# Edge stages of a graph-attention layer: groups of 128 edges with a sum and an add each, in place of 256

## The chip, the cores and the metric

One core of a Trainium2 chip runs the whole program. The metric is the device time of one execution in microseconds (us); less is better. The median of three runs of the kernel before is 8874.8 us (8871.77 to 8880.3).

## What is computed

A graph of 6250 nodes with 256 features and 200,000 edges, sorted by their target node, goes through three graph-attention layers; beside them stand a linear-attention block and a mixture of experts. The change touches the attention layers' edge work and the tables that it reads. Cut to that:

```python
# one layer; src, dst: 200000 edges sorted by dst, plus one loop per node
xh    = (h @ W).reshape(n, heads, d)
alpha = leaky_relu((xh * att_src).sum(-1)[src] + (xh * att_dst).sum(-1)[dst], 0.2)
e     = exp(alpha - segment_max(alpha, dst)[dst])
z     = segment_sum(e, dst)
out   = segment_sum(xh[src] * (e / z[dst])[:, :, None], dst)
```

## The kernel before

**The walk.** `prepare_walk` (first lines of the program) cuts the sorted edges into rows of `GE` = 256 and lays out a list of `NG` = 830 groups. A group is one row of 256 edges seen against one block of 128 target nodes; a row that crosses from one block into the next is listed once for each. There are `TG` = 782 rows and 49 blocks, so 830 groups do, in `NW` = 83 windows of `WG` = 10 groups. The walk counts which rows have passed which block (`passed`, L291, and the products at L362 and L366), fetches three tables by the counts with indirect DMAs on the POOL queue (L268 to L272, 7 of each), and writes the tables `rel`, `cont`, `lanes` and `links` to HBM with DMAs of the SP queue (L215 to L234). Nothing else of the program runs beside it.

**The edge stage.** `edge_phase` runs three times, once a layer, over the 83 windows. A window is 20 slots of 128 edges. For each window:

- POOL (L969) issues 20 indirect DMAs, each of which fetches the 260-float rows of 128 source nodes into one slot of `G`, one of a ring of 4 window buffers. It waits for `summed`, so that the buffer's sums of four windows ago are done.
- VectorE (DVE) builds the scores (`sum_ad`, `sum_scores` at L1132, `leak`), runs the segmented maximum over the lanes (`scan_on` to `join_right`), multiplies each slot by its softmax weight (`weigh`, L1233, five pieces of four slots), builds one-hot matrices of the target nodes (`onehots`, L1225, five pieces of four slots) and adds each group's sum to the accumulator `acc` (`add`, L1251, ten a window).
- TensorE (PE) multiplies one-hots by rows (`sums`, L1071): two products of 128x264, one for each half of a group, into one of three PSUM banks. `wait_past(pe, added, ...)` holds a sum until the add that last read its bank is done. Between the sums PE spreads node scores to the edges (`spread_ad`, L1032, 20 small products) and turns tiles (`turn`, `turn_back`, `spread_fade`).
- ScalarE (ACT) copies the ten node blocks' scores (L988) and takes the exponentials.

The order of the work on each engine is written out by hand in its `step`. In a step for window w, DVE adds the groups of w, prepares the weights of w + 1, and does scores and scans for w + 2. `sum_scores` of w + 2 waits until all 20 gathers of that window have landed. After `place_drops` the next step begins with `sum_ad`, which needs PE's `spread_ad`.

The block of node rows that an add goes to is a run-time value: one word a window holds the first block and nine step bits (`blocks_of`, L914), and each add adds its bit and forms an address in registers. The add of group g > 0 waits for the add before it:

```python
v.wait_ge(summed, WG * w + g + 1)
if g == 0:
    v.wait_ge(faded, w + 1)
else:
    v.wait_ge(added, WG * w + g)
a = acc[:, bass.ds(b, 1), :].rearrange("p a c -> p (a c)")
v.tensor_tensor(a, a, ps_o[BANK_OF[g]][:, 0:GW], ALU.add).then_inc(added, 1)
```

Of the kernel before, what the change touches and what calls it, by code (L numbers as in the profile page):

```python
# [21 lines left out]
P = 128  # L22
# [6 lines left out]
H = 4  # L29
D = C // H  # L30
RW = C + H
GE = 2 * P
GW = RW + H
TG = -(-E // GE)
WG = 10
WS = 2 * WG
# [70 lines left out]
def prepare_walk(nc, src, dst, st, dr):  # L107
# [5 lines left out]
    pad_rows = TG + 1  # L113
    with Phase(nc, "walk") as ph:
# [16 lines left out]
        wordF = ph.sb("wordF", [P, NW, WG])  # L131
        wordS = ph.sb("wordS", [P, NW])
        pow2 = ph.sb("pow2", [P, WG])
        Dg = ph.sb("Dg", [P, GC, 2, P], I32)
        Ng = ph.sb("Ng", [P, GC, 2, P], I32)
        Sg = ph.sb("Sg", [P, GC, 2, P], I32)
        Df = ph.sb("Df", [P, GC, 2, P])
        Nf = ph.sb("Nf", [P, GC, 2, P])
        Sf = ph.sb("Sf", [P, GC, 2, P])
        rel = ph.sb("rel", [P, GC, 2, P])  # L140
        relb = ph.sb("relb", [P, GC, 2, P], BF16)
        last = ph.sb("last", [P, GC, 2, P])
        lanes = ph.sb("lanes", [P, GC, 2, 3, P], BF16)
        links = ph.sb("links", [P, 2, 2, GC, 2], BF16)
        before = ph.sb("before", [1, 2], BF16)
        ps_row = ph.ps("ps_row", [P, 2, 512])
        ps_col = ph.ps("ps_col", [P, 512])
        ps_tr = ph.ps("ps_tr", [P, 4, 512])
# [26 lines left out]
        rowT = -(-NG // 2)  # L175
# [11 lines left out]
        def by_lane(ap, c, n):  # L187

            return ap[2 * c * P:2 * (c * P + n)].rearrange("(p j) -> p j", j=2)

        @block.sync
        def _(sp):
# [21 lines left out]
            for c, n in chunks():  # L214
                sp.dma_start(dr["rel"][c * P:c * P + n, :], relb[0:n, c, :, :].rearrange("p j e -> p (j e)")  # L215
                             ).then_inc(walk_out, 16)
# [3 lines left out]
            for c, n in chunks():  # L220
                sp.dma_start(by_lane(dr["cont"][1:], c, n), links[0:n, 0, 1, c, :]).then_inc(cont_out, 16)
            sp.wait_ge(cont_out, 16 * (GC + 1))
            for c, n in chunks():
                sp.dma_start(links[0:n, 1, 1, c, :], by_lane(dr["cont"], c, n)).then_inc(cont_in, 16)

            sp.wait_ge(lanes_ready, 3)
            for c, n in chunks():
                sp.dma_start(dr["lanes"].rearrange("(g j) x -> g (j x)", j=2)[c * P:c * P + n, :],
                             lanes[0:n, c, :, :, :].rearrange("p j m e -> p (j m e)")).then_inc(walk_out, 16)
            sp.wait_ge(links_ready, 2)  # L230
            for k in range(2):
                for m in range(2):
                    for c, n in chunks():
                        sp.dma_start(by_lane(dr["links"][k, m, :], c, n), links[0:n, k, m, c, :]).then_inc(walk_out, 16)  # L234
# [3 lines left out]
        def _(g):  # L238
# [28 lines left out]
            for c in range(GC):  # L267
                g.indirect_dma_start(Dg[:, c, :, :].rearrange("p a b -> p (a b)"), None, dr["dst_pad"],  # L268
                                     bass.IndirectOffsetOnAxis(grpI[:, c:c + 1], 0)).then_inc(dst_rows, 16)
                g.indirect_dma_start(Ng[:, c, :, :].rearrange("p a b -> p (a b)"), None, dr["dst_next"],  # L270
                                     bass.IndirectOffsetOnAxis(grpI[:, c:c + 1], 0)).then_inc(next_rows, 16)
                g.indirect_dma_start(Sg[:, c, :, :].rearrange("p a b -> p (a b)"), None, dr["src_pad"],  # L272
# [3 lines left out]
        def _(v):  # L276
            ch = Chain(v, dve)
            v.memset(ones[:, :], 1.0).then_inc(iotas, 1)
            for n in range(1, WG):
                ch.add(v.memset(pow2[:, n:n + 1], float(64 * 2 ** (n - 1))))  # L280
# [18 lines left out]
            for c in range(2):  # L299
# [4 lines left out]
            rb = row_blk[:, 0:NG].rearrange("p (w g) -> p w g", g=WG)  # L304
            ch.add(v.tensor_copy(wordF[:, :, 0:1], rb[:, :, 0:1]))
            ch.link(v.tensor_tensor(wordF[:, :, 1:WG], rb[:, :, 1:WG], rb[:, :, 0:WG - 1], ALU.subtract))

            ch.link(v.tensor_tensor(wordF[:, :, 1:WG], wordF[:, :, 1:WG],
                                    pow2[:, 1:WG].unsqueeze(1).broadcast_to([P, NW, WG - 1]), ALU.mult))
# [6 lines left out]
            ch.add(v.tensor_copy(Df[:, :, :, :], Dg[:, :, :, :]))  # L316
            ch.add(v.tensor_copy(Nf[:, :, :, :], Ng[:, :, :, :]))
            v.tensor_copy(Sf[:, :, :, :], Sg[:, :, :, :]).then_inc(rows_ready, 1)
            ch.wait()
            for c in range(GC):  # L320
                v.tensor_scalar(rel[:, c, :, :], Df[:, c, :, :], blk[:, c:c + 1], None, ALU.subtract).then_inc(rows_ready, 1)
            v.tensor_tensor(last[:, :, :, :], Df[:, :, :, :], Nf[:, :, :, :], ALU.not_equal).then_inc(rows_ready, 1)
            for c in range(GC):
                v.tensor_scalar(relb[:, c, :, :], Df[:, c, :, :], blk[:, c:c + 1], None, ALU.subtract).then_inc(rel_ready, 1)
            lane = lanes[:, :, :, :, :].rearrange("p c j m e -> p (c j) m e")
            nodes = Df[:, :, :, :].rearrange("p c j e -> p (c j) e")
            v.wait_ge(rows_ready, 2 + GC)
            v.tensor_scalar(lane[:, :, 0, :], last[:, :, :, :].rearrange("p c j e -> p (c j) e"), -BIG, None, ALU.mult
                            ).then_inc(lanes_ready, 1)
            for m, edge in ((1, 0), (2, P - 1)):  # L330
                v.tensor_tensor(lane[:, :, m, :], nodes, nodes[:, :, edge:edge + 1].broadcast_to([P, GC * 2, P]), ALU.is_equal
# [5 lines left out]
            v.memset(links[:, 1, 1, :, :], 0.0).then_inc(cont_ready, 1)  # L337
            v.wait_ge(lanes_ready, 3)
            onward = links[:, 0, 1, :, :].rearrange("p c j -> p (c j)")
            v.tensor_copy(onward, lane[:, :, 0, P - 1]).then_inc(cont_ready, 1)  # L340
            v.tensor_tensor(links[:, 0, 0, :, :].rearrange("p c j -> p (c j)"), lane[:, :, 0, P - 1], lane[:, :, 1, P - 1], ALU.add
# [2098 lines left out]
```

## Time and profile before

| | |
|---|---|
| median of 3 runs | 8874.8 us (8871.77 to 8880.3) |
| the profiled execution | 8872.0 us, span 8870.2 us, mean granted TensorE clock 0.743 |
| busy share of the span | PE 53%, PE weight loads 38%, DVE 63%, ACT 13%, POOL 60% |
| walk | 0 to 117 us |
| edge stages, first gather to last add | 833.5 to 2964.5, 3176.8 to 5309.4, 5529.1 to 7663.8 us |
| the 20 busiest groups | gathers L969 4755.6 us, sums L1071 3330.2, weights L1233 1501.7, adds L1251 1031.9, one-hots L1225 841.7, node copies L988 528.6 |

A row of the profile names line, engine and operation, what it writes and reads, how often, its busy time and mean duration, and the idle time ahead of it with what ended that. Three stretches of some 2130 us each are the edge stages, 72% of the time. Times of the stages are read from the first and last starts of the lines L969 and L1251.

### The profile page before, as it was taken

The numbers are of one execution on the slowest core, as the hardware profiler recorded it, in microseconds if no ns is written. First come the engines' busy times: TensorE is split into PE (matmuls) and PEld (weight loads), VectorE is DVE, ScalarE is ACT, GpSimd is POOL, SyncE is SP. The second block draws the span as 40 slices with busy tenths as digits, with TensorE's granted clock in tenths as the row PEclk, the third lists the DMA queues.
The fourth block names the chain that finished last, engine by engine and source line by source line (L and its number), as shares of the span: only waits on it lengthen the run. The fifth ranks groups of instructions, "written<-read, shape, count | busy, mean of one in ns | idle before, by whom it ended". The sixth has DMA issues, their size and how long they took to land. (4 is left out here: it accounts for less than half of the span.)

```text
span 8870.2 us, 125935 instructions
## 1 busy us (share of the span) xinstructions
PE 4663.3 (53%) x21027; PEld 3346.5 (38%) x21028; DVE 5618.3 (63%) x15084; ACT 1157.6 (13%) x4944; POOL 5331.0 (60%) x5882
## 2 busy tenths in 40 slices
PE   1853555555555645555555555455555555302992
PEld 1642343444443324433443333334443444202561
DVE  3564666666666856666666668566666666881333
ACT  0322111011111111101111003011111111000220
POOL 1104777777777267777777753777777777305114
PEclk6976777777777667777777775677777777655996
DMA  3004444444444244444444434444444444433114
GB/s 106 26 3 153 136 135 135 134 134 135 135 135 135 85 120 136 135 133 134 135 135 135 133 103 126 138 133 135 135 135 133 135 135 135 123 100 110 55 56 129
DMA packets 477315, 1065.03 MB, mean 120 GB/s; under 512 B 133015, under 2 KB 259621, under 8 KB 475181
## 3 DMA queue, kind: packets, MB, share of 16 engines
q0 software_dynamic: 271728, 750.68, 31.5%
q1 hardware_dynamic: 205164, 310.67, 10.1%
q14 instruction: 396, 3.24, 0.1%
q8 instruction: 27, 0.44, 0.0%
HBM read 960.74 MB, written 102.53 MB: 120 GB/s over the span
## 5 line engine op out<-in xcount | busy, mean ns | idle before, releaser
L969 POOL DMA_INDIRECT edges_G<-rows,edges_index x4980 | 4755.6, 955 | 1547.4 <-issue 1447.8
L1071 PE MATMUL edges_ps_o<-edges_G,edges_OH 128*128 128x264 f32 x9960 | 3330.2, 483 | 2760.7 <-DVE acc L1251 2701.1
L1071 PEld LDWEIGHTS edges_ps_o<-edges_G,edges_OH 128*128 128x128 f32 x9960 | 2199.0, 237 | 3602.3 <-DVE acc L1251 2979.0
L1233 DVE TENSOR_TENSOR edges_G<-edges_G,edges_ps_w 128x1024 f32<-128x1024 f32 x1245 | 1501.7, 1206 | 0.0
L1132 DVE TENSOR_TENSOR edges_tu<-edges_ad,edges_G 128x80 f32<-128x80 f32 x249 | 74.8, 301 | 1698.4 <-DMA edges_G<-rows,edges_index 1698.4
L1251 DVE TENSOR_TENSOR acc<-acc,edges_ps_o 128x264 f32 x2490 | 1031.9, 414 | 38.7 <-issue 4.6
L1225 DVE TENSOR_TENSOR edges_OH<-edges_ps_iota,relT 128x512 f32<-128x512 f32 x1245 | 841.7, 676 | 0.0
L996 ACT ACTIVATE edges_ps_w<-edges_diff 128x80 f32<-128x80 f32 x249 | 60.1, 241 | 5405.6 <-DVE edges_G L1233 5231.5
L988 ACT ACTIVATE edges_node<-terms 128x12 bf16 x2490 | 528.6, 212 | 245.3 <-issue 170.2
L2169 POOL DMA_DIRECT2D yslot<-experts_Y x105 | 56.7, 540 | 458.2 <-DVE experts_Y L2287 458.2
L2273 DVE TENSOR_TENSOR experts_hid<-experts_psH,b 128x512 f32<-128x512 f32 x105 | 72.6, 692 | 320.4 <-PE experts_psH L2193 320.4
L1119 DVE TENSOR_SCALAR edges_OHT<-edges_rels,lane 128x1280 bf16<-128x1280 bf16 x498 | 250.8, 545 | 0.0
L778 PE MATMUL node_psB<-node_Wx,node_hT 128*128 128x264 f32 x588 | 245.1, 562 | 0.0
L1032 PEld LDWEIGHTS edges_ps_ad<-edges_node,edges_OHT 128*128 128x128 bf16 x4980 | 174.6, 101 | 154.1 <-DVE edges_OHT L1119 91.4
L561 POOL DMA_DIRECT2D rows<-node_ext x147 | 79.8, 543 | 245.0 <-ACT node_ext L739 124.1
L2193 PE MATMUL experts_psH<-W,experts_xs 128*128 x420 | 210.5, 624 | 30.1 <-issue 29.4
L1241 DVE TENSOR_TENSOR acc<-acc,edges_fade 128x260 f32 x249 | 107.1, 430 | 176.2 <-issue 176.2
L1032 PE MATMUL edges_ps_ad<-edges_node,edges_OHT 128*128 128x12 bf16 x4980 | 169.4, 171 | 89.2 <-DVE edges_OHT L1119 89.2
L1125 DVE TENSOR_REDUCE edges_ad<-edges_ps_ad 128x80 f32<-128x240 f32 x249 | 100.2, 402 | 173.6 <-issue 169.8
L1480 PE MATMUL route_psA<-ident,route_stage 128*128 128x128 f32 x98 | 32.5, 437 | 322.4 <-DMA route_br<-in_L_ffn_br 322.4
L2208 PE MATMUL experts_psY<-W,experts_hT 128*128 x840 | 198.8, 379 | 0.9 <-DVE experts_hT L2280 0.9
L769 PE MATMUL node_psA<-ident,node_Hn 128*128 128x128 f32 x294 | 90.0, 403 | 142.6 <-DVE node_Hn L681 92.6
(303 smaller groups left out, 5553.0 us busy)
## 6 DMA issues: line engine op xcount, KB each, us to landing
edges_rels<-rel SPq DMA_DIRECT2D x249, 640.0 KB
edges_G<-rows,edges_index POOLq DMA_INDIRECT x4980
edges_links<-links SPq DMA_DIRECT2D x1992, 0.1 KB
rows<-node_ext POOLq DMA_DIRECT2D x147, 130.0 KB, 2.6
node_rows<-rows SPq DMA_DIRECT2D x147, 130.0 KB, 2.1
h<-node_Hn POOLq DMA_DIRECT2D x147, 128.0 KB, 2.5
edges_masks<-lanes SPq DMA_DIRECT2D x996, 15.0 KB
experts_X<-xslot SPq DMA_DIRECT2D x105, 128.0 KB, 2.1
```

Source lines behind the costliest of these rows:

```text
L778: mm = pe.matmul(psB[slot % 2][:, 0:RW + H], hT[:, slot % TILE_RING, k, :], Wx[:, k, :], start=(k == 0), stop=(k == 1))
L969: g.indirect_dma_start(G[n][:, s, 0:RW], None, dr["rows"], bass.IndirectOffsetOnAxis(index[n][:, s:s + 1], 0)).then_inc(gathered[n], 16)
L988: ins = a.activation(node[n][:, g, :], terms[:, bass.ds(b, 1), :, :].rearrange("p a h k -> p (a h k)"), ACT.Copy)
L1032: mm = pe.matmul(ps_ad[:, s * KEPT:(s + 1) * KEPT], OHT[:, s, :], node[n][:, s // 2, :], start=True, stop=True)
L1071: mm = pe.matmul(ps_o[BANK_OF[g]][:, 0:GW], OH[:, 2 * g + j, :], G[n][:, 2 * g + j, :], start=(j == 0), stop=(j == 1))
L1119: v.tensor_scalar(OHT[:, s, :].rearrange("p s e -> p (s e)"), rels[:, c * WG * P:(c + 1) * WG * P], lane[:, 0:1], None, ALU.is_equal).then ...
L1225: v.tensor_tensor(OH[:, 4 * k:4 * k + 4, :], ps_iota.unsqueeze(1).broadcast_to([P, 4, P]), rel.unsqueeze(2).broadcast_to([P, 4, P]), ALU.i ...
L1233: v.tensor_tensor(g4[:, :, :, 0:D], g4[:, :, :, 0:D], ps_w[:, 4 * k:4 * k + 4, :].unsqueeze(3).broadcast_to([P, 4, H, D]), ALU.mult).then_ ...
L1241: v.tensor_tensor(a, a, fade[:, :].unsqueeze(2).broadcast_to([P, H, D + 1]), ALU.mult).then_inc(faded, 1)
L1251: v.tensor_tensor(a, a, ps_o[BANK_OF[g]][:, 0:GW], ALU.add).then_inc(added, 1)
L2193: mm = pe.matmul(psH[slot % 2][:, :], xs[:, slot % 2, k * P:(k + 1) * P], W1[:, bass.ds(e, 1), k, :].rearrange("p a f -> p (a f)"), start= ...
L2208: mm = pe.matmul(psY[slot % 2][:, 0:C], hT[:, slot % 2, c * P:(c + 1) * P], W2[:, bass.ds(e, 1), c, :].rearrange("p a o -> p (a o)"), star ...
```

## The change

`GE` goes from 256 to 128 and `WG` from 10 to 20, so that a window is still 20 slots. A group is now one slot. There are 1563 rows, 1620 groups and 81 windows, so 1620 gathers a stage stand where 1660 stood. PE issues one product for a group instead of two, and DVE adds 20 groups a window instead of 10, always two in a row; ACT copies 20 node blocks. The banks are still three. A window has two words of ten blocks, and each is loaded when it is reached. In the walk all tables have 1620 short rows in place of 830 long ones: 13 chunks in place of 7.

```diff
-GE = 2 * P
+GE = P
 TG = -(-E // GE)
-WG = 10
-WS = 2 * WG
+WG = 20
+WS = WG
+WORD = 10
...
-        rowT = -(-NG // 2)
+        rowT = -(-NG // ROWS)
...
-                for r in range(2):
+                for r in range(ROWS):
                     pe.matmul(ps_row[:, r, 0:rowT], ones[:, :], passed[:, c, r * rowT:(r + 1) * rowT],
...
-    BANK_OF = (0, 1, 2, 0, 1, 2, 0, 1, 2, 1)
-    CHUNKS = WG // 2
+    BANK_OF = (0, 1, 2) * 6 + (0, 1)
+    CHUNKS = WG // 4
...
-            word = eng.value_load(words[0:1, bass.ds(w, 1)], min_val=0, max_val=64 * 2 ** (WG - 1) - 1)
-            b = eng.snap(word & 63)
-            for g in range(WG):
...
+            for half in range(WG // WORD):
+                word = eng.value_load(words[0:1, bass.ds(w * (WG // WORD) + half, 1)], min_val=0, max_val=64 * 2 ** (WORD - 1) - 1)
+                b = eng.snap(word & 63)
+                for g in range(WORD):
...
-                        wait_apart(g, summed, WG * (w - RING) + 2 * k + 2, passed_pool)
+                        wait_apart(g, summed, WG * (w - RING) + 4 * k + 4, passed_pool)
...
-                    for j in range(2):
-                        mm = pe.matmul(ps_o[BANK_OF[g]][:, 0:GW], OH[:, 2 * g + j, :], G[n][:, 2 * g + j, :],
-                                       start=(j == 0), stop=(j == 1))
-                    mm.then_inc(summed, 1)
+                    pe.matmul(ps_o[BANK_OF[g]][:, 0:GW], OH[:, g, :], G[n][:, g, :], start=True, stop=True).then_inc(summed, 1)
...
-                    sums(i, n, range(0, 1))
+                    sums(i, n, range(0, 2))
                 if exists(i, n, 2):
                     spread_ad(*later(i, n, 2))
...
-                wait_past(v, summed, WG * (w - 1) + 2 * k + 2)
+                wait_past(v, summed, WG * (w - 1) + 4 * k + 4)
...
                     add(i, n, 0, b)
+                    add(i, n, 1, next(blocks))
...
-                    add(i, n, 1, next(blocks))
+                    add(i, n, 2, next(blocks))
+                    add(i, n, 3, next(blocks))
                     onehots(i, n, 4)
 
-                    add(i, n, 2, next(blocks))
+                    add(i, n, 4, next(blocks))
+                    add(i, n, 5, next(blocks))
```

The other seven adds of a window are doubled in the same way. On the vector engine, in a window of the loop after `leak`, the order before reads (names of waits that begin with `walk_` or `node` are semaphores that an earlier phase also used; REGISTER_ALU and ISA rows are the register work for waits and addresses):

```order
L1251 REGISTER_ALU [waits edges0_added,edges0_summed]
L1251 REGISTER_ALU
L1251 ISA
L1251 TENSOR_TENSOR acc<-acc,edges_ps_o 128x264
L1225 ISA [waits edges0_summed]
L1225 TENSOR_TENSOR edges_OH<-edges_ps_iota,relT 128x512
L1245 REGISTER_ALU
L1251 REGISTER_ALU [waits edges0_added,edges0_summed]
L1251 REGISTER_ALU
L1251 ISA
L1251 TENSOR_TENSOR acc<-acc,edges_ps_o 128x264
```

and at the same place of the change (where L1251 has become L1245, L1225 has become L1219):

```order
L1245 REGISTER_ALU [waits edges0_added,edges0_summed]
L1245 REGISTER_ALU
L1245 ISA
L1245 TENSOR_TENSOR acc<-acc,edges_ps_o 128x264
L1245 REGISTER_ALU [waits edges0_added,edges0_summed]
L1245 REGISTER_ALU
L1245 ISA
L1245 TENSOR_TENSOR acc<-acc,edges_ps_o 128x264
L1219 ISA [waits edges0_summed]
L1219 TENSOR_TENSOR edges_OH<-edges_ps_iota,relT 128x512
```

Before, another vector operation always stood between two adds of a full window; now the second add of a pair follows the first directly, and its register work stands behind the wait for it.

On the tensor engine, at the start of a window, before:

```order
L1071 MATMUL edges_ps_o<-edges_G,edges_OH 128x264 [waits edges0_added]
L1071 MATMUL edges_ps_o<-edges_G,edges_OH 128x264
L1027 ISA
L1028 REGISTER_ALU [waits walk_copied]
L1032 MATMUL edges_ps_ad<-edges_node,edges_OHT 128x12 [waits walk_same,walk_rows_ready]
L1032 MATMUL edges_ps_ad<-edges_node,edges_OHT 128x12 x19
```

and of the change:

```order
L1067 MATMUL edges_ps_o<-edges_G,edges_OH 128x264 [waits edges0_added] x2
L1024 ISA
L1025 REGISTER_ALU [waits walk_copied]
L1029 MATMUL edges_ps_ad<-edges_node,edges_OHT 128x12 [waits walk_same,walk_rows_ready]
L1029 MATMUL edges_ps_ad<-edges_node,edges_OHT 128x12 x19
```

The one sum ahead of `spread_ad` used bank 0, last read by add 6 of the window before; the second of the two that stand there now uses bank 1, which add 19 of the window before, its last, reads.

## Rows read from the trace of the kernel before

**Rows 1.** The page's groups: line, operation, count; busy us, mean ns; idle before.

```profile
L969 POOL DMA_INDIRECT edges_G<-rows,edges_index x4980 | 4755.6, 955 | 1547.4 <-issue 1447.8
L1071 PE MATMUL edges_ps_o<-edges_G,edges_OH 128*128 128x264 f32 x9960 | 3330.2, 483 | 2760.7 <-DVE acc L1251 2701.1
...
L1132 DVE TENSOR_TENSOR edges_tu<-edges_ad,edges_G 128x80 f32<-128x80 f32 x249 | 74.8, 301 | 1698.4 <-DMA edges_G<-rows,edges_index 1698.4
```

**Rows 2.** The waits: who waited for whom, us in total, times, longest.

```profile
DVE edges_tu L1132 <- DMA edges_G<-rows,edges_index: 1698.4, 249, 21.0
...
DVE edges_ad L1125 <- issue: 169.8, 55, 3.5
```

**Rows 3.** First stage by line: count, ns min/median/max, first and last start.

```profile
L969 POOL DMA_INDIRECT edges_G<-rows,edges_index x1660: 942/946/1258, 833.5 to 2921.7; - x185
```

```profile
L1132 DVE TENSOR_TENSOR edges_tu<-edges_ad,edges_G x83: 299/301/303, 860.3 to 2925.6; 128x80 f32<-128x80 f32 x83
```

```profile
L1251 DVE TENSOR_TENSOR acc<-acc,edges_ps_o x830: 375/418/430, 896.5 to 2964.1; 128x264 f32 x166
```

**Rows 4.** DVE in order of time, one window of the second stage: start, us.

```profile
4009.48 0.30 DVE L1132 TENSOR_TENSOR edges_tu<-edges_ad,edges_G 128x80 f32<-128x80 f32 x1 [7.12 <-DMA edges_G<-rows,edges_index]
...
4023.83 0.42 DVE L1251 TENSOR_TENSOR acc<-acc,edges_ps_o 128x264 f32 x1
4024.17 0.34 DVE L1193 SCALAR_TENSOR_TENSOR edges_greatest<-edges_masks,edges_rightT,edges_half 128x128 f32<-128x128 bf16 x1
...
4025.35 0.40 DVE L1125 TENSOR_REDUCE edges_ad<-edges_ps_ad 128x80 f32<-128x240 f32 x1
...
4026.87 0.43 DVE L1251 TENSOR_TENSOR acc<-acc,edges_ps_o 128x264 f32 x1
4034.82 0.30 DVE L1132 TENSOR_TENSOR edges_tu<-edges_ad,edges_G 128x80 f32<-128x80 f32 x1 [7.52 <-DMA edges_G<-rows,edges_index]
```

**Rows 5.** DVE in order of time, end of the third stage.

```profile
7660.64 0.43 DVE L1251 TENSOR_TENSOR acc<-acc,edges_ps_o 128x264 f32 x1 [0.37 <-DVE acc L1251]
7661.44 0.43 DVE L1251 TENSOR_TENSOR acc<-acc,edges_ps_o 128x264 f32 x1 [0.37 <-DVE acc L1251]
7662.24 0.43 DVE L1251 TENSOR_TENSOR acc<-acc,edges_ps_o 128x264 f32 x1 [0.37 <-DVE acc L1251]
```

**Rows 6.** Register work of DVE's sequencer on line L1251: count, ns min/median/max.

```profile
L1251 DVEq ALU_OP  x4482: 45/45/50, 911.2 to 7663.2; - x195
...
L1251 DVEq FUSED_REGOPS  x2241: 67/74/88, 911.3 to 7663.3; - x187
```

**Rows 7.** PE by stretches: us, PE busy (count), granted clock, DMA share, GB/s.

```profile
4011.00:4018.00 7.00, 6.54 (x21) 0.61 0.65 200
...
7633.00:7664.00 31.00, 22.82 (x91) 1.00 0.00 1
```

**Rows 8.** PE in order of time: merged runs, their records at the end.

```profile
4011.46 2.13 PE L1071 MATMUL edges_ps_o<-edges_G,edges_OH 128*128 128x264 f32 x4 [7.88 <-DVE acc L1251]
...
4022.85 0.65 PE L1032 MATMUL edges_ps_ad<-edges_node,edges_OHT 128*128 128x12 bf16 x20
```

```profile
7661.93 1.16 PE L1071 MATMUL edges_ps_o<-edges_G,edges_OH 128*128 128x264 f32 x4 [0.38 <-DVE acc L1251]
```

**Rows 9.** The walk in order of time; the last row begins the next phase.

```profile
20.01 4.26 DVE L291 TENSOR_SCALAR walk_passed<-walk_iota_g,walk_threshold 128x896 bf16<-128x896 f32 x7
...
20.84 5.01 PE L362 MATMUL walk_ps_row<-walk_passed,walk_ones 128*128 128x415 bf16 x14 [20.84 <-DVE walk_passed L291]
...
25.65 1.45 PE L366 MATMUL walk_ps_col<-walk_ones,walk_passed 128*128 128x1 bf16 x49
...
71.74 3.05 SPq L221 DMA_DIRECT2D cont<-walk_links  x7
...
88.86 19.30 SPq L234 DMA_DIRECT2D links<-walk_links  x28
...
117.47 0.39 SPq L1441 DMA_DIRECT2D turn_qkv_w<-in_L_mix_Wqkv  x1
```

More of the change, by code:

```diff
@@ L278, in _ @@
             v.memset(ones[:, :], 1.0).then_inc(iotas, 1)
-            for n in range(1, WG):
+            for n in range(1, WORD):
                 ch.add(v.memset(pow2[:, n:n + 1], float(64 * 2 ** (n - 1))))
@@ L1031, in spread_ad @@
                 for s in range(WS):
[L1032 removed]
+                    mm = pe.matmul(ps_ad[:, s * KEPT:(s + 1) * KEPT], OHT[:, s, :], node[n][:, s, :], start=True, stop=True)
                 mm.then_inc(ad_spread, 1)
@@ L1081, in step @@
                 if here:
-                    sums(i, n, range(1, 5))
+                    sums(i, n, range(2, 10))
                 if exists(i, n, 1):
@@ L1085, in step @@
                 if here:
-                    sums(i, n, range(5, 7))
+                    sums(i, n, range(10, 14))
                 if exists(i, n, 1):
@@ L1091, in step @@
                 if here:
-                    sums(i, n, range(7, 10))
+                    sums(i, n, range(14, 20))
             over_windows(pe, step, 2, 2)
@@ L1279, in step @@
                     weigh(i, n, 3)
-                    add(i, n, 3, next(blocks))
+                    add(i, n, 6, next(blocks))
+                    add(i, n, 7, next(blocks))
                 if one:
@@ L1286, in step @@
                 if here:
-                    add(i, n, 4, next(blocks))
+                    add(i, n, 8, next(blocks))
+                    add(i, n, 9, next(blocks))
                     weigh(i, n, 4)
-                    add(i, n, 5, next(blocks))
+                    add(i, n, 10, next(blocks))
+                    add(i, n, 11, next(blocks))
                 if one:
@@ L1295, in step @@
                 if here:
-                    add(i, n, 6, next(blocks))
+                    add(i, n, 12, next(blocks))
+                    add(i, n, 13, next(blocks))
                 if two:
@@ L1303, in step @@
                 if here:
-                    add(i, n, 7, next(blocks))
+                    add(i, n, 14, next(blocks))
+                    add(i, n, 15, next(blocks))
                 if two:
@@ L1312, in step @@
                 if here:
-                    add(i, n, 8, next(blocks))
+                    add(i, n, 16, next(blocks))
+                    add(i, n, 17, next(blocks))
                 if two:
@@ L1320, in step @@
                 if here:
-                    add(i, n, 9, next(blocks))
+                    add(i, n, 18, next(blocks))
+                    add(i, n, 19, next(blocks))
                 if two:
```

140 lines of the change are left out of this document (67 added, 73 removed).

## The prediction

> **What bounds the kernel now.** I read the page's groups first. The costliest is the gather of L969 on POOL, 4980 instructions of 955 ns, and the idle time ahead of them is almost all its own issuing, 1447.8 us [rows 1]. So POOL never rests inside an edge stage: in the first stage 1660 gathers start between 833.5 and 2921.7 [rows 3], one each 2088.2 / 1659 = 1.259 us, and a window of 20 takes 25.2 us. The reader should then look for who waits for POOL. DVE does, once a window, in front of L1132, for the landing of the gathers: 249 waits, 1698.4 us [rows 1, 2], 6.8 us each on average and 7.12 and 7.52 in a plain window of the second stage [rows 4]. PE's idle time of 2760.7 us is a wait for DVE's adds [rows 1], and costs nothing while DVE itself waits. ACT is busy for 13% of the span. **POOL sets the pace, and DVE has some 6.5 us a window to spare.**
>
> How long is DVE's own window? From the add scores of L1132 at 4009.48 to the end of the last add ahead of the next wait, 4026.87 + 0.43, are 17.82 us [rows 4]. Once in a pass of the loop, so in every fourth window, DVE stops for about 3 us ahead of L1125: 169.8 / 249 = 0.68 us a window [rows 2]. That makes 18.5. By subtraction it is 25.2 - 6.8 = 18.4, and a little more, since the first waits of each stage (the longest is 21.0) are in the 6.8. I take 18.7.
>
> **The change part by part.** The sum is made against the profiled execution, 8872.0 us, which is 2.8 us under the median of 8874.8. A difference of 0.2%, some 18 us, is about what a measurement of this kernel can tell from none.
>
> *Fewer gathers.* 1620 in place of 1660 a stage, 120 in all, at 1.259 us [rows 3]: -151 us, if POOL goes on setting the pace.
>
> *Ten more adds a window, in pairs.* Between two adds that have another operation between them, an add occupies DVE for 0.34 us: the one at 4023.83 is followed by L1193 at 4024.17 [rows 4]. An add right behind another is dearer. Full windows of before have none, but the last window of a stage has, since the work for later windows is missing there: adds at 7660.64, 7661.44 and 7662.24, so 0.80 us from one to the next, 0.37 of it idle and put down to the add before [rows 5]. The second add waits until the first has ended (0.43), and only then does DVE's sequencer do the two ALU operations and the register move for the block's address, of 45, 45 and 67 to 74 ns [rows 6]; with another operation in between, all this lies under that operation. The next instruction again follows 0.34 us after the second add. Each extra add thus costs 0.80 us: 10 x 0.80 = 8.0 us a window. 18.7 + 8.0 = 26.7, more than POOL's 25.2. **DVE becomes the bound.** The second word of blocks is loaded behind a `weigh`, whose duration covers it; I take nothing, and as its upper bound 1.1 us, the whole distance from the end of L1125 (4025.75), behind which the word is loaded now, to the window's first add at 4026.87 [rows 4].
>
> *PE's shorter lead.* Three banks held six slots of sums and now hold three. At the window's start the second sum waits for the last add of the window before, and `spread_ad` stands behind it, and `sum_ad` on DVE behind that. PE's sum starts 0.49 us after the start of the add that frees its bank (7661.44 to 7661.93) [rows 5, 8]; a sum is then half of the 1.16 us that two take, and `spread_ad` is 0.65 us [rows 8]: 0.49 + 0.58 + 0.65 = 1.7, and 0.1 to 0.2 for the release. DVE gets to L1125 1.52 us after the start of the last add (4023.83 to 4025.35) [rows 4], so it now waits 0.3 us there. The same holds ahead of `scan_on` (sum 13, `spread_fade`, `turn`, the exponential of `fades`) and of `differences`, with some 0.1 us each. These are for PE at full clock. With the dips that the 3 us stop a loop pass may cause I take 0.6 us a window in all; bounds are 0 and 2.5. **DVE's window: 27.3 us.**
>
> *A stage.* The first two waits stay POOL's: L1132 first comes 26.8 us after the first gather (860.3 - 833.5) [rows 3], and the third time at 26.8 + 2 x 25.2 = 77.2. From there DVE sets the pace for 78 windows: 78 x 27.3 = 2129.4. Behind the last L1132 stood 2964.1 + 0.4 - 2925.6 = 38.9 us [rows 3]; in them are now 29 extra adds of 0.80 us: 62.1. Sum 2268.7, against 2131.0 before (833.5 to 2964.5): +137.7, three times: +413. The saved gathers are lost in this, as POOL now waits for `summed`.
>
> *The walk*, which nothing covers, grows from 7 chunks to 13 [rows 9]. The comparison of 0.61 us on 896 elements takes about 1.1 on 1664, for 13 chunks; PE has 52 products of 405 columns in place of 14 of 415 at 0.36 us each, and 169 in place of 49 of 0.03 us: +16 us (it is 14 if PE's clock rises, 18 if not). The 18 more indirect gathers go at POOL's 1.25 us: +22.5. On the SP queue each table takes six more DMAs of 0.44 us (`cont` out and in, `lanes`): +8; and `links` 52 issues in place of 28 of 0.69 us: +16.6. Sum +63; bounds 45 and 75. DVE's copies out of PSUM lie under the `links` issues.
>
> *At nothing:* ten more node copies a window on ACT, which is idle most of a window; same bytes in `rels` and `masks`; same 20 products a window on PE.
>
> Total: 8872 + 413 + 63 = 9348, say **9345 us**.
>
> **Rivals.**
>
> *The adds still fit (faster).* If an extra add costs less than (25.2 - 18.7) / 10 = 0.65 us, POOL keeps the pace. Its place is the gap between the adds of a pair, and 0.65 us is the point from which it decides. With the 0.34 us of rows 4 a stage is 26.8 + 80 x 25.2 + 38.9 + 29 x 0.34 = 2091.6, so -39.4, three times -118, and with the walk -55: 8817 us. For it speaks that 0.34 is what 2490 adds mostly cost, against it the three pairs of rows 5, and that two adds depend on each other in either kernel. Chance 0.05. The Trainium skill, VectorE: DVE Perf Modes, section "The DRAIN you can't avoid", says that chained vector operations take the same time with a semaphore after each as with one after the last, so that the semaphore costs nothing extra; by it a pair would cost two operations' own time, and this rival would hold. The trace disagrees, with 0.37 us idle between two such adds [rows 5], the register work among it.
>
> *PE's lead is too short (much slower).* With PE at its half clock, 1.2 GHz, two sums take 2.13 us and not 1.16 [rows 8], and the three chains above cost DVE about 1.2, 1.0 and 0.3 us: a window of 29.3 to 29.7, a stage of 77.2 + 78 x 29.5 + 62.1 = 2440, +928 in all, with the walk 9863 us. It decides if PE stays at half clock in most windows. After a gap of 7.88 us PE ran at 0.61 of full clock on average; in the 31 us at the end of a stage, where its gaps are short, at 1.00 [rows 7, 8]. The gaps will be short in the change, so I give it 0.10.
>
> *A middle case.* Extra adds cost 0.70 to 0.75 us inside the loop and PE costs nothing: windows of 25.8, a stage of 2151.7, 3 x 20.7 = +62 and +63 for the walk: 8997 us. Rows 5 are from code without a loop, in which some register work is missing or better placed; but what loop code adds there would rather lengthen a pair. 0.10.
>
> **How the numbers follow.** The forecast has 0.75. Its own range, from a window of 26.5 (nothing but the adds, slightly cheaper) to 28.5 (0.7 us more for PE and the upper bound of the word's load, or a second 3 us stop in each loop pass, 0.75 us a window), with a walk of 45 to 75, is 9150 to 9640 us. I give 9120 to 9630, which leaves out most of the three rivals. Faster by over 0.2%: 0.04. Within: 0.02. Slower: 0.94.
>
> **What would show it.** In the changed profile: DVE's wait for the gathers ahead of the score add is gone but for the first two or three windows of a stage; POOL has idle time put down to PE's sums; gathers start one each 27.3 / 20 = 1.37 us; the second add of each pair shows 0.37 us of idle time and stands 0.80 us behind the first; the reduction of L1119 (once L1125) waits some tenths of a us for PE; PE's granted clock in the stages is above the span's 0.743 of now; the walk ends near 180 us. It is wrong if DVE still waits for gathers in most windows, if the pairs stand under 0.65 us apart, or if DVE's idle time is put down to PE by over 2 us a window.

## The result and the profile after

| | before | after |
|---|---|---|
| median | 8874.2 us (8870.9 to 8880.3, 8 runs) | 9623.7 us (9615.2 to 9631.7, 8 runs) |
| ratio | | 1.0843, 95% interval [1.0831, 1.0855] |
| span of the profiled execution | 8870.2 us | 9621.3 us |
| the three stages, first gather to last add | 2131, 2133, 2135 us | 2351, 2366, 2352 us |
| first gather of the first stage | 833.5 us | 918.3 us |

The kernel is 749 us slower: +670 in the edge stages, +85 ahead of the first of them, nearly all of it the walk. The time lies at the range's upper edge, 279 us above the number that was forecast.

The page's groups of the kernel after, as in [rows 1]:

```profile
L1067 PE MATMUL edges_ps_o<-edges_G,edges_OH 128*128 128x264 f32 x9720 | 4726.0, 616 | 2026.7 <-DVE acc L1245 1940.9
L966 POOL DMA_INDIRECT edges_G<-rows,edges_index x4860 | 4628.8, 952 | 2198.9 <-issue 1336.1
...
L1245 DVE TENSOR_TENSOR acc<-acc,edges_ps_o 128x264 f32 x4860 | 2061.3, 424 | 1013.2 <-DVE acc L1245 890.5
```

POOL's idle time ahead of the gathers has grown by 650 us and issuing is no longer all of it. The adds of DVE now have 890.5 us of idle time ahead of them that is put down to the add before.

DVE's and POOL's waits in the second stage (who for whom: us, times, longest), as in [rows 2]:

```profile
DVE acc L1245 <- DVE acc L1245: 302.6, 770, 0.7
DVE edges_ad L1119 <- issue: 71.4, 17, 4.6
...
DVE edges_tu L1126 <- DMA edges_G<-rows,edges_index: 47.6, 3, 19.7
DVE edges_ad L1119 <- PE edges_ps_ad L1029: 45.1, 61, 2.3
DVE edges_run L1140 <- ACT edges_fade L1003: 23.7, 36, 0.8
```

```profile
POOL edges_G L966 <- PE edges_ps_o L1067: 289.9, 228, 6.6
```

The wait for gathers that stood in every window is left in three of 81, those at the stage's start. POOL waits for PE's sums instead, which wait for DVE's adds. So DVE is the bound. Four lines show what has grown on DVE: the second adds of the pairs, PE's late `spread_ad` (L1119) and ACT's late exponential ahead of `scan_on` (L1140), and the stop that comes once in a pass of the loop (L1119, <-issue), which was there before.

DVE in order of time, one window of the second stage, as in [rows 4]:

```profile
4004.95 0.14 DVE L1193 TENSOR_TENSOR edges_drop<-edges_leftT,edges_greatest 128x1 f32<-128x1 f32 x1
4005.13 0.23 DVE L1200 TENSOR_SCALAR edges_dropped<-heads,edges_drop 128x4 f32<-128x4 f32 x1
4009.41 0.41 DVE L1119 TENSOR_REDUCE edges_ad<-edges_ps_ad 128x80 f32<-128x240 f32 x1 [4.04 <-issue]
...
4011.08 0.43 DVE L1245 TENSOR_TENSOR acc<-acc,edges_ps_o 128x264 f32 x1
4011.89 0.43 DVE L1245 TENSOR_TENSOR acc<-acc,edges_ps_o 128x264 f32 x1 [0.38 <-DVE acc L1245]
4012.23 0.29 DVE L1126 TENSOR_TENSOR edges_tu<-edges_ad,edges_G 128x80 f32<-128x80 f32 x1
...
4037.04 0.41 DVE L1119 TENSOR_REDUCE edges_ad<-edges_ps_ad 128x80 f32<-128x240 f32 x1 [0.68 <-PE edges_ps_ad L1029]
```

The pair stands 0.81 us apart, with 0.38 idle, as the end of a stage showed it before [rows 5]; L1126 follows without a wait. From one window's scores to the next are 28.35, 28.54 and 28.35 us on the mean of the three stages, 28.4 in all. The loop's stop of 4.04 us and PE's lateness of 0.68 stand ahead of the same L1119, in different windows.

The mean granted clock and busy times of the second stage (us, PE busy, weight loads, DVE, ACT, POOL, clock, DMA share, GB/s), first before, then after:

```profile
3176.00:5309.00 2133.00, 1155.97 (x5312) 837.30 (x5312) 1428.07 (x3663) 230.82 (x1162) 1585.20 (x1660) 0.76 0.47 132
3480.00:5850.00 2370.00, 1615.24 (x5184) 871.42 (x5184) 1770.25 (x4385) 413.96 (x1945) 1540.60 (x1622) 0.63 0.42 117
```

PE's clock fell from 0.76 of full speed to 0.63; a mean of 0.63 lies between the two levels of 1.2 and 2.4 GHz and nearer the lower. The queue of SP in the walk, as in [rows 9]:

```profile
108.09 6.02 SPq L223 DMA_DIRECT2D cont<-walk_links  x13
134.22 6.00 SPq L226 DMA_DIRECT2D walk_links<-cont  x13
140.26 6.15 SPq L230 DMA_DIRECT2D lanes<-walk_lanes  x13
146.46 34.62 SPq L236 DMA_DIRECT2D links<-walk_links  x52
199.04 0.40 SPq L1445 DMA_DIRECT2D turn_qkv_w<-in_L_mix_Wqkv  x1
```

The next phase begins at 199.0 and not at 117.5: +82 us.

### The profile page after: what moved, and what is told of

It reads as the page before. It is cut to its first block and busy times, and to the rows that moved or that the text cites. A ratio compares the mean times of both kernels' runs of the same rounds, so it can differ in the third digit from the quotient of the medians.

```text
span 9621.3 us, 151561 instructions
## 1 busy us (share of the span) xinstructions
PE 6071.5 (63%) x20798; PEld 3451.5 (36%) x20799; DVE 6658.2 (69%) x17267; ACT 1705.4 (18%) x7290; POOL 5222.3 (54%) x5780
## 3 DMA queue, kind: packets, MB, share of 16 engines
q0 software_dynamic: 266208, 734.51, 28.5%
## 5 line engine op out<-in xcount | busy, mean ns | idle before, releaser
L1067 PE MATMUL edges_ps_o<-edges_G,edges_OH 128*128 128x264 f32 x9720 | 4726.0, 616 | 2026.7 <-DVE acc L1245 1940.9
L966 POOL DMA_INDIRECT edges_G<-rows,edges_index x4860 | 4628.8, 952 | 2198.9 <-issue 1336.1
L1067 PEld LDWEIGHTS edges_ps_o<-edges_G,edges_OH 128*128 128x128 f32 x9720 | 2280.9, 279 | 4141.6 <-DVE acc L1245 3937.0
L1245 DVE TENSOR_TENSOR acc<-acc,edges_ps_o 128x264 f32 x4860 | 2061.3, 424 | 1013.2 <-DVE acc L1245 890.5
L1227 DVE TENSOR_TENSOR edges_G<-edges_G,edges_ps_w 128x1024 f32<-128x1024 f32 x1215 | 1468.3, 1209 | 0.0
L985 ACT ACTIVATE edges_node<-terms 128x12 bf16 x4860 | 1031.7, 212 | 482.3 <-issue 344.4
L1219 DVE TENSOR_TENSOR edges_OH<-edges_ps_iota,relT 128x512 f32<-128x512 f32 x1215 | 825.4, 679 | 0.0
L1119 DVE TENSOR_REDUCE edges_ad<-edges_ps_ad 128x80 f32<-128x240 f32 x243 | 98.9, 407 | 307.8 <-issue 174.5
L2197 PE MATMUL experts_psH<-W,experts_xs 128*128 x420 | 209.6, 622 | 29.2 <-issue 28.4
```

What stands on the lines that cost most here:

```text
L966: g.indirect_dma_start(G[n][:, s, 0:RW], None, dr["rows"], bass.IndirectOffsetOnAxis(index[n][:, s:s + 1], 0)).then_inc(gathered[n], 16)
L985: ins = a.activation(node[n][:, g, :], terms[:, bass.ds(b, 1), :, :].rearrange("p a h k -> p (a h k)"), ACT.Copy)
L1067: pe.matmul(ps_o[BANK_OF[g]][:, 0:GW], OH[:, g, :], G[n][:, g, :], start=True, stop=True).then_inc(summed, 1)
L1219: v.tensor_tensor(OH[:, 4 * k:4 * k + 4, :], ps_iota.unsqueeze(1).broadcast_to([P, 4, P]), rel.unsqueeze(2).broadcast_to([P, 4, P]), ALU.i ...
L1227: v.tensor_tensor(g4[:, :, :, 0:D], g4[:, :, :, 0:D], ps_w[:, 4 * k:4 * k + 4, :].unsqueeze(3).broadcast_to([P, 4, H, D]), ALU.mult).then_ ...
L2197: mm = pe.matmul(psH[slot % 2][:, :], xs[:, slot % 2, k * P:(k + 1) * P], W1[:, bass.ds(e, 1), k, :].rearrange("p a f -> p (a f)"), start= ...
```

## The experiments

Three questions stood: is it the pair of adds, and what in it; does PE's short lead cost more than I said; what does the walk cost. The kernel before was timed beside them on the same chip: 8868.9 us (13 runs) for the first four kernels, 8869.8 (15) for the next four, 8871.3 (17) for the last four. Ratios are to these. "Less than the change" compares with the 9623.7 us above. DVE's window is the mean distance between the score adds of two windows, from a stage's third window on.

### PE: the small products ahead of the sums

```diff
-                if here:
-                    sums(i, n, range(0, 2))
                 if exists(i, n, 2):
                     spread_ad(*later(i, n, 2))
                 if here:
-                    sums(i, n, range(2, 10))
+                    sums(i, n, range(0, 10))
```

> The changed kernel with one edit on TensorE: spread_ad of window w+2 is issued ahead of the first two sums of window w, so that it no longer stands behind the sum that waits for the last add of the window before. Theory A (of the 9.8 us that a DVE window grew, 8.1 are the pairs of adds and about 1.7 are waits for PE, the largest in front of the reduction L1119): the wait of L1119 for PE goes, 0.5 to 0.6 us in each window, so -110 to -140 us, 9490 to 9515 us; the pairs stay 0.80 us apart. Rival B (the waits for PE are one lack of lead that moves elsewhere when one is removed): less than 40 us less, 9585 us or more.

Measured: 9467.0 us, ratio 1.0677 [1.0659, 1.0695], so 157 us less than the change, more than the 110 to 140 that I expected. `sum_ad` waits for PE in 3 windows and no longer in 180. DVE's window is 27.6 to 27.9 us, not 28.4. PE's lateness is real, and this one order was worth more than the whole 0.6 us a window (140 us) that the prediction gave to PE.

### DVE: no two adds adjacent

The 20 adds are spread over the step so that another operation stands between any two; `turn_onehots` is split in halves for that, the second word of blocks is loaded behind the eighth add, and PE's step is fitted to the new order, with `spread_ad` ahead of the sums as in the run before this.

```diff
                     add(i, n, 0, b)
-                    add(i, n, 1, next(blocks))
                 if two:
                     sum_scores(*next2)
                 if here:
                     weigh(i, n, 2)
+                put(1)
...
+                put(2)
+                if three:
+                    turn_onehots(*next3, 0)
+                put(3)
+                if three:
+                    turn_onehots(*next3, 1)
+                put(4)
```

> The changed kernel with DVE's step reordered so that no two adds of a full window are adjacent (20 adds, each behind another vector operation; the two halves of the OHT comparison are split; the second word of blocks is loaded behind weigh 4), and PE's step fitted to it (spread_ad first, turn_back after sum 5, spread_fade and turn after sum 9). Same instructions otherwise. Theory A (the dear part is the gap inside a pair): DVE's window falls by some 4.5 us for the pairs and 1 us or more for PE, under POOL's 25.2 us; gathers start 1.26 us apart again, a stage is 26.8 + 80 x 25.2 + about 50 = 2093 us in place of 2357, and the time 8830 us (8800 to 8880). Rival B (three banks of half the work keep DVE waiting for PE whatever its order): windows over 27 us, 9300 us or more.

Measured: 8882.3 us, ratio 1.0016 [1.0006, 1.0025]; 741 of the 749 us are back, with the groups of 128, three banks and the long walk still in. The 741 are not the price of the pairs alone: PE's order is changed too, and the gain ends where POOL sets the pace. DVE in order of time, and its two largest waits of the second stage:

```profile
4001.11 0.42 DVE L1253 TENSOR_TENSOR acc<-acc,edges_ps_o 128x264 f32 x1
4001.45 0.68 DVE L1227 TENSOR_TENSOR edges_OH<-edges_ps_iota,relT 128x512 f32<-128x512 f32 x1
4002.05 0.42 DVE L1253 TENSOR_TENSOR acc<-acc,edges_ps_o 128x264 f32 x1
4002.39 0.41 DVE L1148 TENSOR_TENSOR_SCAN edges_run<-edges_masks,edges_ps_x 128x128 f32<-128x128 bf16 x1
4002.76 0.43 DVE L1253 TENSOR_TENSOR acc<-acc,edges_ps_o 128x264 f32 x1
```

```profile
DVE edges_tu L1134 <- DMA edges_G<-rows,edges_index: 167.6, 59, 19.8
DVE edges_ad L1127 <- issue: 73.5, 17, 4.7
```

Most adds are followed by the next operation after 0.33 to 0.35 us, and DVE waits for gathers again, 1.5 us a window. Its own window, without these waits, is 23.8 us and POOL's 25.3. I had expected 8830 and was 52 us short. The terms, from both traces: fewer gathers 120 x 1.259 = -151; walk +82; a gather 1.263 us after the other in place of 1.259, 4860 x 0.004 = +20; and from a stage's last scores to its last add 59.8 us in place of 38.9, +63 for three. Together +14, and +13.5 was measured. The last was missing from what I expected: at the end of a stage the other work is not there to stand between, and the extra adds follow one another at 0.80 us again.

PE's clock is the surprise here. A stretch of its second stage, with the columns as above:

```profile
3250.00:5300.00 2050.00, 1362.96 (x5073) 719.16 (x5073) 1701.42 (x4297) 380.29 (x1880) 1539.75 (x1606) 0.81 0.46 133
```

The sums are the same single products as in the change, and the granted clock is 0.81, above the 0.76 of before. So single products alone did not bring the clock down to 0.63; it goes with the order of the adds and sums on the two engines.

### The walk's transfers put together

```diff
-            for c, n in chunks():
-                sp.dma_start(by_lane(dr["cont"][1:], c, n), links[0:n, 0, 1, c:c + 1]).then_inc(cont_out, 16)
+            sp.dma_start(dr["cont"][1:1 + whole].rearrange("(c p) -> p c", p=P), links[:, 0, 1, 0:GC - 1], allow_slow_non_contiguous=True).then_inc(cont_out, 16)
+            sp.dma_start(by_lane(dr["cont"][1:], GC - 1, rest), links[0:rest, 0, 1, GC - 1:GC]).then_inc(cont_out, 16)
```

and the same for `cont` inwards and the four parts of `links`: 12 issues in place of 78.

> The changed kernel with the walk's cont and links DMAs merged: one DMA for the 12 full chunks and one for the rest, so 12 issues in place of 78; the same bytes in the same 2-byte elements. Theory C (the walk grew by 82 us where 63 were expected because the writes of single 2-byte elements land late, 18 to 20 us after the last issue): the issues go, the landing stays or grows, and the time falls by 0 to 20 us. Rival D (it is all issue time on the SP queue, 0.46 to 0.67 us each): 66 issues fewer, -35 to -42 us.

Measured: 9583.3 us, ratio 1.0808 [1.0790, 1.0826], 40 us less than the change. My theory C (0 to 20 us) missed, and the time is in the range of rival D. SP's queue:

```profile
108.59 0.63 SPq L224 DMA_DIRECT2D cont<-walk_links  x1
122.90 0.39 SPq L226 DMA_DIRECT2D walk_links<-cont  x1
...
140.78 8.31 SPq L237 DMA_DIRECT2D links<-walk_links  x1
164.93 0.39 SPq L1446 DMA_DIRECT2D turn_qkv_w<-in_L_mix_Wqkv  x1
```

The next phase begins 34 us earlier. Rival D's count of issues is still not the whole account: the last issue of `links` now stands for 8.31 us, and the landing did shrink, but did not go: from the last `cont` issue to the first read back are 13.7 us, 20.1 in the change and 7.7 before.

### The kernel before with 81 of its windows

The last two windows are left out, on all engines:

```diff
-            rounds = (NW - ahead) // RING
+            rounds = (NW - 2 - ahead) // RING
```

> The kernel before, walking 81 of its 83 windows in each stage: it leaves out the last 20 groups of 256 edges, so their sums are missing. It prices the one thing the change is to save where POOL sets the pace. If POOL's pace holds, 120 gathers less at 1.259 us: -151 us, 8723 us. If something else sets the end of a window, less than that.

Measured: 8721.1 us, ratio 0.9834 [0.9818, 0.9850], where 8723 was expected: 148 us for 120 gathers, 1.23 us each. This is what the fewer gathers are worth, where POOL is the bound.

### Adds apart and the walk put together

The last two edits in one kernel.

> The two edits that helped, together: adds apart (8882 us) and the merged cont and links DMAs of the walk (-40 us alone). With POOL setting the pace of the stages and nothing beside the walk they should add up: 8842 us, ratio to the kernel before 0.997. If the walk's saving is lost (covered by something in this order), 8880 us.

Measured: 8853.6 us, ratio 0.9982 [0.9973, 0.9991], 29 us less than with the adds apart alone and 12 above the 8842 of a full sum. Of the kernels that leave nothing out and keep the groups of 128 it is the one that comes out below the kernel before, if by 0.18%, which is less than the 0.2% that I said can be told.

### A control: the row of indices from SBUF

The fourth bank needs room; `ps_iota`, which the one-hots read from PSUM, has one. Here it is read from SBUF, and the bank is left idle.

```diff
-        ps_iota = ph.ps("ps_iota", [P, 512])[:, 0:P]
+        ps_iota = iota[:, :]
```

> Control for the next two: the changed kernel with the row of numbers for the one-hots read from SBUF and not from a PSUM bank, which frees a bank and leaves it unused. Expected: DVE's one-hot operation of 0.68 us changes by under 0.1 us, five a window, so within 80 us of 9624.

Measured: 9573.5 us, ratio 1.0793 [1.0774, 1.0813]; window 28.2 us. That is 50 us less than the change, within the 80 expected and yet clear of its spread. Half of it is the loop's stop, 149.0 us in place of 174.5 in all; why it is shorter stays open. The group of gathers on its page:

```profile
L966 POOL DMA_INDIRECT edges_G<-rows,edges_index x4860 | 4791.0, 986 | 1987.9 <-issue 1354.0
```

The one-hots' duration hardly moves (681 ns, 679 in the change), but a gather takes 986 ns in place of 952. POOL had slack, so it cost nothing here.

### Four banks for the sums

```diff
-    BANKS = 3
-    BANK_OF = (0, 1, 2) * 6 + (0, 1)
+    BANKS = 4
+    BANK_OF = (0, 1, 2, 3) * 5
```

> As the control, with the freed bank as a fourth bank for the sums, so that PE leads by four groups of 128 and not three; the second sum of a window now waits for add 17 of the window before, and not for 19. Theory A (about 1.7 us a window are waits for PE, from its short lead): most of them go, 1.0 to 1.5 us a window, -230 to -350 us against the control; the pairs stay 0.80 us apart, so POOL's pace is not reached. Rival E (the waits come from PE's half clock alone, lead does not matter): under 60 us less.

Measured: 9218.3 us, ratio 1.0393 [1.0374, 1.0412], 355 us less than the control, 5 more than theory A allowed at most. DVE's waits in 3480 to 5600 us:

```profile
DVE acc L1244 <- DVE acc L1244: 270.4, 685, 0.8
DVE edges_ad L1118 <- issue: 48.3, 17, 3.1
DVE acc L1234 <- issue: 46.5, 77, 0.9
DVE acc L1244 <- PE edges_ps_o L1067: 19.9, 53, 0.4
```

The waits of L1118 for PE and of `scan_on` for ACT, 39.8 and 11.0 us in the control, are gone. Apart from small waits of the adds (19.9 us for PE), what is left of the change are those of the pairs. The window is 26.65 to 26.83 us: 18.7 + 8.0. So the fourth bank is worth 1.5 us a window against the control, and the pairs cost 8.0. The clock moves with it: PE's is 0.70 in 3500 to 5500 us, 0.63 in the control, so the 1.5 are the lead and what it does to the clock together.

### A warmer PE

The control, with a product of two constant 128x128 tiles behind 16 of the 20 sums, into the idle bank.

```diff
+                    if g not in (0, 1, 9, 13):
+                        pe.matmul(ps_spare[:, 0:P], ident[:, :], iota[:, :], start=True, stop=True)
```

> As the control, with a product of two constant tiles (128x128, float) into the freed bank behind 16 of the 20 sums of a window; its result is not used. It keeps PE busier between its waits. If PE's clock (0.63 of full in the stages of the changed kernel) fell because PE has too little to do between waits, the granted clock rises above 0.85, and with it the waits of DVE for PE shrink by 0.5 us a window or more: -100 to -200 us against the control. If the clock does not rise, the time grows, since each extra product of 0.3 to 0.5 us stands ahead of a sum: +0 to +200 us.

Measured: 9469.6 us, ratio 1.0676 [1.0657, 1.0696], 104 us less than the control. PE and the other engines in 3500 to 5500 us, first the control, then this kernel, with the granted clock third from the end:

```profile
3500.00:5500.00 2000.00, 1400.17 (x4506) 752.60 (x4507) 1533.71 (x3809) 361.92 (x1704) 1421.19 (x1445) 0.63 0.43 123
3500.00:5500.00 2000.00, 1456.52 (x6931) 1109.63 (x6930) 1563.38 (x3897) 367.41 (x1728) 1429.33 (x1462) 0.85 0.44 124
```

The profile has two records for each sum, and one takes 502 ns on the mean, in place of 613 in the control. More work on PE made the kernel faster. The clock that PE lost is thus part of PE's lateness, worth some 0.4 us a window of the 1.5, net of what the added products themselves hold up.

### Adds to a fixed block

```diff
-                a = acc[:, bass.ds(b, 1), :].rearrange("p a c -> p (a c)")
+                a = acc[:, 0, :]
```

> The changed kernel with the block of the sums left out as an index: each of the 20 adds of a window adds to block 0 of the tile of sums, so no add takes its address from a register; the wait of each add for the add before it stays. It leaves out the choice of the block, so the sums are not those of the reference. Theory R (of the 0.80 us between two adjacent adds, the part beyond an add's own time is register work that stands behind the wait for the add before): the second add of a pair follows the first after 0.53 to 0.57 us, the window falls from 28.5 to about 25.9 us, and the kernel from 9624 by 2.6 x 234 = 610 us to about 9015 us (8950 to 9100). Rival S (all of the gap is the signal from one add to the next): the pair stays at 0.75 to 0.80 us and the kernel gains less than 100 us.

Measured: 8829.9 us, ratio 0.9953 [0.9937, 0.9969], 120 us below the range of 8950 to 9100. A pair of adds is one row of the timeline, from the first's start to the second's end:

```profile
4000.48 0.24 DVE L1131 SCALAR_TENSOR_TENSOR edges_alpha<-edges_tu 128x80 f32<-128x80 f32 x1
4000.64 0.95 DVE L1245 TENSOR_TENSOR acc<-acc,edges_ps_o 128x264 f32<-128x264 f32 x2
4001.51 0.69 DVE L1219 TENSOR_TENSOR edges_OH<-edges_ps_iota,relT 128x512 f32<-128x512 f32 x1
```

0.95 less the second add's 0.43 leaves 0.52; the mean of 2445 pairs is 0.53. The first theory holds: 0.27 us of each pair is register work behind the wait. The window fell further than expected, from 28.4 to 25.2 us, level with POOL's 20 gathers, whose idle time is 1510.4 us, 1349.1 of it issuing. Of these 3.2 us the pairs are 10 x (0.81 - 0.53) = 2.8. The rest is other waits, over the three stages: those of L1119 for PE fell from 132.7 to 94.3 us, 0.2 us a window, and those of `scan_on` for ACT from 82.9 to 39.2, of which 24.9 came back there as idle time put down to issuing. The loop's stop hardly changed, 174.5 and 167.2 us in all.

### Adds to two tiles in turn

```diff
-                else:
-                    v.wait_ge(added, WG * w + g)
-                a = acc[:, bass.ds(b, 1), :].rearrange("p a c -> p (a c)")
+                elif g > 1:
+                    v.wait_ge(added, WG * w + g - 1)
+                a = acc[:, 0, :] if g % 2 == 0 else other[:, :]
```

> As the run with the fixed block, and the odd adds of a window go to a second tile of the same size, so that an add waits for the add two before it and not for its neighbour. It leaves out the choice of the block and the merging of the two tiles. If the rest of the pair's gap is the signal from the first add to the second, the pair falls to 0.34 to 0.45 us, VectorE's window to 24 us or less, and the 20 gathers of a window at some 1.25 to 1.26 us each become the bound: 8880 us (8840 to 8920). If the pair keeps 0.53 us or more, the gap is not the signal, and the time is within 60 us of that of the fixed block with one tile.

Measured: 8823.8 us, ratio 0.9947 [0.9927, 0.9966]. The time is below the 8840 to 8920 that was expected; the adds are as expected:

```profile
4000.87 0.42 DVE L1247 TENSOR_TENSOR acc<-acc,edges_ps_o 128x264 f32<-128x264 f32 x1
4001.21 0.43 DVE L1247 TENSOR_TENSOR edges_other<-edges_other,edges_ps_o 128x264 f32<-128x264 f32 x1
4001.55 0.69 DVE L1221 TENSOR_TENSOR edges_OH<-edges_ps_iota,relT 128x512 f32<-128x512 f32 x1
```

0.34 us from one add to the next (median of 2445 pairs); DVE's own window, without its waits for gathers, is 23.9 us and POOL's 25.2. The 0.80 us of a pair is thus taken apart: 0.34 an add's own time, 0.19 the wait for the add before, 0.27 the address. The last run changed the wait and the tile together, so whether the same tile would hold the second add without a wait is not shown. With one tile, though, the wait is where the time goes: in the trace of the fixed block DVE's wait instruction (L1243) begins 0.04 us after the end of the first add, and the second add 0.07 us after that. The Trainium skill, VectorE: DVE Perf Modes, section "The DRAIN you can't avoid", says that a semaphore after each of several chained vector operations costs nothing extra. Both runs here set one after each add; what they add to that is that waiting for the neighbour's costs 0.19 us. The times alone tell little here: both runs are held by POOL.

### The kernel before with its walk put together

The same edit of the walk, 12 issues in place of 36.

> The kernel before with the transfers of continuations and links of the walk put together, 12 issues of them in place of 36. Of the walk only its share of the issues goes: 10 x 0.44 + 20 x 0.69 = 18 us, so 8852 us (8840 to 8865). If the issues lie beside other work in this kernel, it stays within 5 us of the kernel before.

Measured: 8866.2 us, ratio 0.9994 [0.9985, 1.0004], 5 us less, not told from nothing. SP's queue:

```profile
71.92 0.39 SPq L222 DMA_DIRECT2D cont<-walk_links  x1
80.91 0.39 SPq L224 DMA_DIRECT2D walk_links<-cont  x1
...
87.15 8.59 SPq L235 DMA_DIRECT2D links<-walk_links  x1
...
110.94 0.39 SPq L1442 DMA_DIRECT2D turn_qkv_w<-in_L_mix_Wqkv  x1
```

The next phase begins 6.5 us earlier, not 18. One issue of `links` now stands for 8.59 us; the last is over at 97.5, 10.7 us earlier than before, and from there to the next phase are 13.5 us where 9.3 stood. My count of issues times their duration was the wrong model of the walk. This also weakens the gain of the run with adds apart and the walk put together: 0.9982 against the 0.9994 here are 11 us, and the intervals overlap.

### Adds apart, the walk put together, four banks

> The run with adds apart and the merged walk (8854 us), and in it the fourth bank for the sums, as in the run with four banks. If GpSimd's gathers alone set the stages there, a slack for VectorE and TensorE is worth only the end of each stage: 8840 to 8858 us. If the wait of the gathers for free buffers still counted in some windows, it falls by more than 15 us, to below 8838 us.

Measured: 8894.3 us, ratio 1.0028 [1.0016, 1.0039]: 41 us slower than with three banks, outside both expectations. The gathers, here and in the run with adds apart, walk put together and three banks:

```profile
L974 POOL DMA_INDIRECT edges_G<-rows,edges_index x4860 | 4692.7, 966 | 1510.2 <-issue 1381.6
```

```profile
L974 POOL DMA_INDIRECT edges_G<-rows,edges_index x4860 | 4658.0, 958 | 1510.2 <-issue 1358.1
```

34.7 us more in gathers, with the same idle time ahead of them, where POOL is the bound: that is most of the 41. As in the control, the one-hots read the row of indices from SBUF here; a gather's median duration is 946 ns in both, and only the slow ones are slower. The other two kernels with the row in SBUF have means of 971 ns (four banks) and 977 (the warmer PE), and no kernel with the row in PSUM is above 959. The Trainium skill, SBUF — State Buffer, section "SBUF: two separate sides", says that VectorE and GpSimd share a pair of SBUF ports, and that a vector operation with two SBUF inputs and a GpSimd operation that reads SBUF hold each other up. The one-hots have two such inputs once their row lies in SBUF, and on the side of the gathers the two pairs of runs agree: +34 ns a gather in the control, +8 here. The one-hots themselves show next to nothing of it, +2 and +3 ns. That the ports are the cause is the page's account; no run here shows them. Why 8 and not 34 stays open; the bank and the row were not changed apart in this kernel.

## Why the prediction was right in its cause and short in its size

- **DVE becomes the bound, POOL idles: right.** Waits for gathers are left in three windows a stage, the pitch of gathers is 1.40 us, and the adds apart, with PE's order fitted to them, bring 741 us back.
- **An extra add in a pair costs 0.80 us: right**, 0.81 in the change, and 8.0 for ten of them with four banks. That the register work stands behind the wait was argued; the fixed block shows it with 0.27 of the 0.46 us above an add's own time, the two tiles the wait for the neighbour with 0.19.
- **PE's shorter lead, 0.6 us a window: mis-sized, and the step that failed most.** It measured 1.5 to 1.7: the window is 28.4 where 27.3 was forecast; it is 28.2 in the control and 26.7 with a fourth bank. The chains are the ones that the prediction named, but dearer: in the second stage L1119 waits 45.1 us for PE, 0.56 a window where 0.3 was summed, and `scan_on` 23.7 us, 0.29 where some 0.1 was. I computed the three chains for PE at full clock and added only a little for dips. My own row had shown 0.61 of full clock behind a gap [rows 7], and two products at 2.13 us [rows 8]; I set it aside because the gaps would be short in the change. They were (in the second stage, behind its first windows, none is above 5 us, and before they went up to 8.6), and **the clock went down instead, from 0.76 to 0.63 in the stage**, the step of the forecast that had the wrong sign. Short gaps were thus the wrong sign to go by; what sets the clock in each of these orders stays open. The warmer PE shows about 0.4 us of the term to be the clock.
- **Where the 279 us are.** The stages grew by 670 us where 413 were forecast, 257 more: a window is 1.1 us longer than forecast, 0.9 to 1.1 of it this term, and 3 x 78 x 1.1 = 257. The walk adds 19. The two leave 3 us of the distance.
- **The rival of a PE at half clock** (windows of 29.3 to 29.7) did not come either: the 28.4 us lie about midway between it and the forecast of 27.3.
- **The range held in part by luck.** Its upper window of 28.5 us adds up as the 26.7 of the pairs, 0.7 for PE and 1.1 for the load of the second word. PE took 1.5 to 1.7, more than twice its share there, though the prediction's own upper bound for PE was 2.5. The load took little: all idle time of the adds that is put down to no other engine (L1245 <- issue) is 38.8 us, 0.2 a window. The room that held the result had been given to another term.
- **The walk, +63 us: mis-sized**, +82. The issues came as said: `links` 34.62 us, +15.3. Missed were the landings: 20.1 us from the last `cont` issue to the first read back, 7.7 before, and 18.0 from the last `links` issue to the next phase, 9.3 before: +21. The products' share came out 4.5 us smaller: the gathers begin at 39.25 us, before at 27.80. The remaining 3 us are small excesses of the other parts.
- **The saved gathers are lost: right.** They are worth 148 us where POOL is the bound.
- **The end of a stage, 62.1 us: right.** From the last scores to the last add are 62.7 to 63.0 us; with the adds apart it is 59.8.

## What to carry to other kernels

When an engine has slack, count what a doubled small operation costs in the place where it is put, not its busy time: the same ten adds cost 8.0 us a window in pairs and about 5 with another operation in between, for no change in work. A wait ahead of register work makes that work serial; put something between, or form the address ahead of the wait (which no run here tried). When an engine's buffers are halved in slots, size the chain through it at both levels of its clock and keep both ends in the range. And when a transfer of small elements is cut or joined, read its landing beside its issue.

## What the runs showed of the hardware that I had not expected

- PE's granted clock fell, 0.76 to 0.63, when its product pairs became single products that waited for pairs of DVE's adds. With 16 constant products a window it was 0.85, and the kernel 104 us faster. With the same single products and the adds apart it was 0.81.
- Two adds of which the second waits for the first start 0.53 us apart, and two that add to different tiles without that wait 0.34, both with fixed addresses. It is 0.80 with the wait and an address in a register.
- One-hots that read their row from SBUF and not from PSUM keep their duration and lengthen the gathers of another engine, from 952 to 986 ns on the mean.
- 1620 single elements of 2 bytes, in 13 transfers, took 20.1 us from the last issue to the read back; 830 pairs of 4 bytes, in 7 transfers, 7.7.
